# Two halves of the LSTM gates in the same PSUM columns, in all three groups

### What does this kernel compute?

```python
xW = jnp.einsum('ntd,dg->ntg', x, Wx) + b          # (2, 2048, 4*512)
def step(carry, xw_t):
    prev_h, prev_c = carry
    a = xw_t + prev_h @ Wh                         # (2, 512) @ (512, 2048)
    i = jax.nn.sigmoid(a[:, :Hdim])
    f = jax.nn.sigmoid(a[:, Hdim:2 * Hdim])
    o = jax.nn.sigmoid(a[:, 2 * Hdim:3 * Hdim])
    g = jnp.tanh(a[:, 3 * Hdim:])
    next_c = f * prev_c + i * g
    next_h = o * jnp.tanh(next_c)
    return ((next_h, next_c), next_h)
```

### What does the change do?

Each group's gates are cut in two halves (FOLD 2). Both halves are written to the same PSUM columns, the second half two rows below the first, with a stationary window moved by two columns. So a group takes 128, 64 and 64 PSUM columns, and a transpose reads those; each sum yields both halves. The rows of 4 steps fill a tile where it was 8, so the inputs are injected every 4 steps, in two halves. The matmuls of 256 and 128 columns become two each of 128 and 64. gc, pre and uv are laid out by group. The three order lists differ, and the input stores begin later in a chunk.

```diff
-INJECT = 8
+FOLD = (2, 2, 2)
-PE_ORDER = [(0, 0), (0, 1), (1, 1), (0, 2), (1, 0), (1, 2), (2, 2), (2, 1), (2, 0)]
-DVE_ORDER = [("tr", 0), ("tr", 1), ("sum", 0), ("sum", 1), ("tr", 2), ("mul", 0), ("sum", 2), ("cell", 0),
-             ("mul", 1), ("cell", 1), ("mul", 2), ("h", 0), ("high", 0), ("cell", 2), ("low", 0), ("high", 1),
-             ("h", 1), ("high", 2), ("low", 1), ("h", 2), ("low", 2)]
-ACT_ORDER = [("gates", 0), ("sig", 0), ("gates", 1), ("gates", 2), ("tanh", 0), ("tanh", 1), ("sig", 1),
+PE_ORDER = [(0, 0), (0, 1), (1, 1), (0, 2), (1, 0), (1, 2), (2, 1), (2, 2), (2, 0)]
+DVE_ORDER = [("tr", 0), ("sum", 0), ("tr", 1), ("sum", 1), ("mul", 0), ("tr", 2), ("cell", 0), ("mul", 1),
+             ("sum", 2), ("cell", 1), ("h", 0), ("high", 0), ("mul", 2), ("low", 0), ("cell", 2), ("h", 1),
+             ("high", 1), ("low", 1), ("high", 2), ("h", 2), ("low", 2)]
+ACT_ORDER = [("gates", 0), ("gates", 1), ("sig", 0), ("tanh", 0), ("gates", 2), ("tanh", 1), ("sig", 1),
...
+        def row_of(t, g, q):
+            if FOLD[g] == 2:
+                return 8 * (t % 4) + 2 * q
+            return 8 * (t % 8 // 2) + 2 * (t % 2)
...
-                        cols = GATES * NC * (hi - lo)
+                        cols = n * P // FOLD[g]
...
-                for g, (lo, hi) in enumerate(SLICES):
-                    for j in range(NJ):
-                        pe.matmul(ps8[32 * j:32 * j + 32, g, 0:(hi - lo) * P], pick[:, t // INJECT, :],
-                                  xg_of[:, j, lo:hi, :], start=True, stop=False,
-                                  tile_position=(0, 32 * j), skip_group_check=True)
+                for g in range(NG):
+                    f = FOLD[g]
+                    if t % (8 // f) == 0:
+                        for q in range(f):
+                            at = 2 * (f - 1) - 2 * q
+                            for j in range(NJ):
+                                pe.matmul(ps8[32 * j:32 * j + 32, g, 0:cols_of(g)],
+                                          pick[f][:, t // (8 // f), at:at + 32], fold_of(xg_of[:, j], g, q),
+                                          start=(q == 0), stop=False, tile_position=(0, 32 * j), skip_group_check=True)
...
-                    if t % INJECT == 0:
-                        wait_dve(pe, t - 1, *(("tr", g) for g in range(NG)))
+                    if any(t % (8 // f) == 0 for f in FOLD):
+                        wait_dve(pe, t - 1, *(("tr", g) for g in range(NG) if t % (8 // FOLD[g]) == 0))
...
-                                for j in range(NJ):
-                                    ins = pe.matmul(ps8[32 * j:32 * j + 32, g, 0:(hi - lo) * P],
-                                                    h_cols[:, k, t % INJECT, :],
-                                                    whm_of[:, k, part, j, lo:hi, :],
-                                                    start=False, stop=last, tile_position=(0, 32 * j),
-                                                    skip_group_check=True)
-                                    if last:
-                                        ins.then_inc(pe_gates[s], 1)
+                                for q in range(FOLD[g]):
+                                    window = H_AT - row_of(t, g, q)
+                                    for j in range(NJ):
+                                        ins = pe.matmul(ps8[32 * j:32 * j + 32, g, 0:cols_of(g)],
+                                                        h_cols[:, k, t % 2, window:window + 32],
+                                                        fold_of(whm_of[:, k, part, j], g, q), start=False,
+                                                        stop=last and q == FOLD[g] - 1, tile_position=(0, 32 * j),
+                                                        skip_group_check=True)
+                                        if last and q == FOLD[g] - 1:
+                                            ins.then_inc(pe_gates[s], 1)
...
+def cols_of(g):
+
+    return (SLICES[g][1] - SLICES[g][0]) * P // FOLD[g]
+
+
+def fold_of(strip, g, q):
+
+    lo, hi = SLICES[g]
+    if FOLD[g] == 1:
+        return strip[:, lo:hi, :]
+    if hi - lo == 2:
+        return strip[:, lo + q, :]
+    return strip[:, lo, q * (P // 2):(q + 1) * (P // 2)]
```

More of the change, by code:

```diff
@@ L53 @@
 XW_FIRST = 1
-STORE_FIRST = GROUP - INJECT
-PE_ORDER = [(0, 0), (0, 1), (1, 1), (0, 2), (1, 0), (1, 2), (2, 2), (2, 1), (2, 0)]
-DVE_ORDER = [("tr", 0), ("tr", 1), ("sum", 0), ("sum", 1), ("tr", 2), ("mul", 0), ("sum", 2), ("cell", 0),
-             ("mul", 1), ("cell", 1), ("mul", 2), ("h", 0), ("high", 0), ("cell", 2), ("low", 0), ("high", 1),
-             ("h", 1), ("high", 2), ("low", 1), ("h", 2), ("low", 2)]
-ACT_ORDER = [("gates", 0), ("sig", 0), ("gates", 1), ("gates", 2), ("tanh", 0), ("tanh", 1), ("sig", 1),
+STORE_FIRST = GROUP - 4
+H_AT = 32
+PE_ORDER = [(0, 0), (0, 1), (1, 1), (0, 2), (1, 0), (1, 2), (2, 1), (2, 2), (2, 0)]
[3 more added lines that the diff above has]
+ACT_ORDER = [("gates", 0), ("gates", 1), ("sig", 0), ("tanh", 0), ("gates", 2), ("tanh", 1), ("sig", 1),
              ("sig", 2), ("tanh", 2)]
@@ L86, in build @@
         identf = sb("identf", [P, P], F32)
-        pick = sb("pick", [P, GROUP // INJECT, 4 * INJECT], F32)
+        pick = {f: sb(f"pick{f}", [P, GROUP * f // 8, 32 + 2 * (f - 1)], F32) for f in sorted(set(FOLD))}
         ones = sb("ones", [1, P], F32)
@@ L123, in build @@
         turned_gates = work[:, 4096:4608]
[L124 to L128, removed]
+        h_cols = work[:, 4608:4864].bitcast(F16).rearrange("p (k t c) -> p k t c", k=NK, t=2)
+        pre_all = sb("pre_all", [P, NK * GATES * BATCH], F32)
+        gc_all = sb("gc_all", [P, NK * (GATES + 1) * BATCH], F32)
+        uv_all = sb("uv_all", [P, NK * 2 * BATCH], F32)
         tanh_c = sb("tanh_c", [P, NK, BATCH], F32)
@@ L204, in wait_dve, with group @@
             eng.wait_ge(dve_done[s], i * n_dve + max(DVE_ORDER.index(x) for x in instructions) + 1)
+        def group(g):
+            lo, hi = SLICES[g]
+            n, w = hi - lo, (hi - lo) * BATCH
+            return lo, hi, n, w, gc_all[:, lo * 10:hi * 10], pre_all[:, lo * 8:hi * 8], uv_all[:, lo * 4:hi * 4]
+        def row_of(t, g, q):
+            if FOLD[g] == 2:
+                return 8 * (t % 4) + 2 * q
+            return 8 * (t % 8 // 2) + 2 * (t % 2)
         block = ctx.enter_context(nc.Block())
@@ L266, in _ @@
             pool.memset(identf[:, :], 0.0).then_inc(consts, 1)
-            pool.memset(pick[:, :, :], 0.0).then_inc(consts, 1)
+            for made in pick.values():
+                pool.memset(made[:, :, :], 0.0).then_inc(consts, 1)
             pool.memset(ones[:, :], 1.0).then_inc(consts, 1)
-            pool.wait_ge(consts, 3)
+            pool.wait_ge(consts, 2 + len(pick))
             pool.affine_select(out=identf[:, :], in_=identf[:, :], compare_op=ALU.not_equal, fill=1.0,
                                base=0, pattern=[[-1, P]], channel_multiplier=1).then_inc(consts, 1)
-            pool.wait_ge(consts, 4)
+            pool.wait_ge(consts, 3 + len(pick))
             for b in range(BATCH):
-                for r in range(INJECT):
-                    pool.tensor_copy(pick[:, :, 4 * r + b],
-                                     identf[:, b * GROUP + r:(b + 1) * GROUP:INJECT]).then_inc(consts, 1)
+                for f, made in pick.items():
+                    for r in range(8 // f):
+                        row = (8 * r + 2) if f == 2 else 8 * (r // 2) + 2 * (r % 2)
+                        pool.tensor_copy(made[:, :, row + b],
+                                         identf[:, b * GROUP + r:(b + 1) * GROUP:8 // f]).then_inc(consts, 1)
             with pool.Fori(0, BATCH) as b:
@@ L370, in _ @@
                     for what, g in ACT_ORDER:
-                        lo, hi = SLICES[g]
+                        lo, hi, n, w, gc, pre, uv = group(g)
                         if what == "gates":
                             wait_dve(act, t, ("sum", g))
-                            act.activation(gc[:, lo:hi, 0:6], pre[:, lo:hi, 0:6], ACT.Tanh, scale=unscale_half)\
+                            act.activation(gc[:, 0:3 * w], pre[:, 0:3 * w], ACT.Tanh, scale=unscale_half)\
                                 .then_inc(done, 1)
@@ L377, in _ @@
                             wait_dve(act, t, ("sum", g))
-                            act.activation(gc[:, lo:hi, 8:10], pre[:, lo:hi, 6:8], ACT.Sigmoid, scale=unscale)\
+                            act.activation(gc[:, 4 * w:5 * w], pre[:, 3 * w:4 * w], ACT.Sigmoid, scale=unscale)\
                                 .then_inc(done, 1)
@@ L381, in _ @@
                             wait_dve(act, t, ("cell", g))
-                            act.activation(tanh_c[:, lo:hi, :], gc[:, lo:hi, 6:8], ACT.Tanh, scale=0.5)\
+                            act.activation(tanh_c[:, lo:hi, :].rearrange("p k b -> p (k b)"), gc[:, 3 * w:4 * w], ACT.Tanh,
+                                           scale=0.5)\
```

(52 more changed lines are left out.)

### What did one profiled run look like?

One profiled execution on the slowest core, in us unless ns is written; L12 is line 12 of the kernel. 1 busy time (PEld: TensorE's weight loads), 2 busy tenths in 40 slices (PEclk: granted clock), 3 DMA queues, 4 the chain that ended last, 5 costly groups with the idle time before them and its releaser, 6 DMA issues.

```text
span 7751.9 us, 478139 instructions
## 1 busy us (share of the span) xinstructions
PE 5547.4 (72%) x206857; PEld 4361.2 (56%) x206857; DVE 5876.0 (76%) x43694; ACT 2754.9 (36%) x18896; POOL 62.6 (1%) x38
## 2 busy tenths in 40 slices
PE   8866777776667777667777676677766677776666
PEld 4345555555555555555555555555555555555555
DVE  7977777777777777777777777777777777777777
ACT  2123333333333333333333333333333333333333
POOL 0100000000000000000000000000000000000000
PEclk9989999999999999999999999999999999999999
DMA  2000000000000000000000000000000000000000
GB/s 82 0 28 8 9 6 8 9 7 8 9 9 6 9 8 7 8 9 6 8 9 7 9 9 9 6 8 9 7 9 9 9 6 8 9 7 8 9 8 7
DMA packets 83020, 78.19 MB, mean 10 GB/s; under 512 B 69941, under 2 KB 69961, under 8 KB 79689
## 3 DMA queue, kind: packets, MB, share of 16 engines
q1 hardware_dynamic: 80674, 45.63, 2.2%
q10 hardware_dynamic: 40, 0.01, 0.0%
HBM read 19.94 MB, written 8.39 MB: 4 GB/s over the span
## 4 chain that ended last, share of the span: by engine, by line
DVE 52%; PE 44%; issue 3%; DMA 0%; ACT 0%; SPq 0%; DVEq 0%; ACTq 0%
PE ps L702 35%; DVE work L533 21%; DVE pre L537 8%; DVE gc L546 7%; DVE uv L542 5%; PE ps L661 4%; DVE work L561 3%; DVE work L557 2%; PE ps L615 2%; DVE work L550 2%; PE ps L650 1%; DVE pair_a L465 1%; PE ps L670 0%; DMA work<-in_x_dram 0%; DVE work L489 0%
## 5 line engine op out<-in xcount | busy, mean ns | idle before, releaser
L702 PE MATMUL ps<-wh_parts,work 128*32 128x256 f16 (+1 forms) x196608 | 4029.1, 238 | 1961.0 <-DVE work L561 1954.2
L702 PEld LDWEIGHTS ps<-wh_parts,work 128*32 128x32 f16 x196608 | 3565.9, 97 | 2674.1 <-DVE work L561 2541.0
L533 DVE STREAM_TRANSPOSE work<-ps 128x128 f32<-128x128 f32 (+1 forms) x6144 | 1985.1, 349 | 1617.6 <-PE ps L702 1616.9
L374 ACT ACTIVATE gc<-pre 128x6 f32<-128x6 f32 (+1 forms) x6144 | 1252.8, 204 | 4482.2 <-DVE pre L537 4482.2
L382 ACT ACTIVATE tanh_c<-gc 128x2 f32<-128x2 f32 (+1 forms) x6144 | 1219.5, 198 | 103.6 <-DVE gc L546 24.4
L561 DVE SCALAR_TENSOR_TENSOR work<-work 128x2 f16<-128x2 f32 (+1 forms) x6144 | 979.1, 159 | 70.8
L546 DVE SCALAR_TENSOR_TENSOR gc<-uv 128x2 f32<-128x2 f32 (+1 forms) x6144 | 961.7, 157 | 70.8
L557 DVE TENSOR_TENSOR work<-gc,tanh_c 128x2 f32<-128x2 f32 (+1 forms) x6144 | 974.6, 159 | 31.8 <-PE ps L670 24.0
L378 ACT ACTIVATE gc<-pre 128x2 f32<-128x2 f32 (+1 forms) x6144 | 963.0, 188 | 0.0
L550 DVE SCALAR_TENSOR_TENSOR work<-gc,tanh_c 128x2 f16<-128x2 f32 (+1 forms) x6144 | 961.5, 156 | 1.2
L542 DVE SCALAR_TENSOR_TENSOR uv<-gc 128x4 f32<-128x4 f32 (+1 forms) x6144 | 920.6, 150 | 0.0
(11 more groups left out here) (73 smaller groups left out, 840.4 us busy)
## 6 DMA issues: line engine op xcount, KB each, us to landing
work<-xT SPq DMA_DIRECT2D x66, 256.0 KB, 3.0
work<-in_x_dram SPq DMA_DIRECT2D x8, 1024.0 KB, 5.5
out_dram<-work SPq DMA_DIRECT2D x64, 128.0 KB, 2.3
wx_sb<-in_L_cond_Wh_dram SPq DMA_DIRECT2D x1, 4096.0 KB, 14.9
wx_sb<-in_L_cond_Wx_dram SPq DMA_DIRECT2D x4, 1024.0 KB, 4.9
wh_parts<-in_L_cond_W_f_dram SPq DMA_DIRECT2D x1, 1024.0 KB, 5.5
wh_parts<-in_L_cond_W_i_dram SPq DMA_DIRECT2D x1, 1024.0 KB, 7.9
wh_parts<-in_L_cond_W_h_dram SPq DMA_DIRECT2D x1, 1024.0 KB, 10.1
```

Of the source, the lines that this page charges most:

```text
L374: act.activation(gc[:, lo:hi, 0:6], pre[:, lo:hi, 0:6], ACT.Tanh, scale=unscale_half)\
L533: ins = dve.transpose(turned_gates[:, lo * P:lo * P + cols], ps8[:, g, 0:cols])
L702: ins = pe.matmul(ps8[32 * j:32 * j + 32, g, 0:(hi - lo) * P], h_cols[:, k, t % INJECT, :], whm_of[:, k, part, j, lo:hi, :], start=False, ...
```

### How long did it take before?

| | |
|---|---|
| time, median of 3 (lowest, highest) | 7759.68 us (7757.4, 7765.88) |
| profiled execution, its span | 7754.1 us, 7751.9 us |
| TensorE, matmuls busy | 5547.4 us, 72%, 206857 matmuls |
| TensorE, weight loads busy | 4361.2 us, 56% |
| VectorE busy | 5876.0 us, 76%, 43694 instructions |
| ScalarE busy | 2754.9 us, 36% |
| chain that ended last | VectorE 52%, TensorE 44%, issue 3% |
| granted TensorE clock | 0.99 of 2.4 GHz |

### Did it help?

Change in run time: +64.3%.

| | before | after |
|---|---|---|
| time, median, us | 7759.68 | 12748.85 (12737.65 to 12757.57) |
| ratio, 95% interval | | 1.643 (1.641 to 1.645) |
| span of the profiled execution, us | 7751.9 | 12749.9 |
| TensorE matmuls, and as many weight loads | 206857 | 421897 |
| share of "issue" in the chain that ended last | 3% | 27% |

The kernel became 64% slower: (12748.85 - 7759.68) / 2048 = 2.44 us more for each step, so about 5.9 us where it was 3.46.

What follows compares the result with a forecast made beforehand. The 2048 serial steps of the recurrence were taken to bound the kernel: -0.27 + 0.02 + 0.09 = -0.16 us a step, times 2048 = -330 us, plus 20 us for a slower pair rate, gave 7450 us, range 7220 to 7800.

Steps and rivals of the forecast that it cites:

- a serial loop of 3.46 us: Each recurrence step: 1.28 us of matmuls until the first group completes, then about 2.17 us of transposes through products to new h.
- the transposes shorten the chain by 0.27 us a step: Transposes before the sums: 298, 222 and 222 ns forecast; one instead of two ahead of the first sum, -0.27 us a step.
- 192 matmuls would go in the place of 96: Recurrent matmuls on TensorE: a pair every 7 to 8 ns, so the first group only 0.02 us later.
- a burst: Start of a step: four matmuls and eight loads out within 0.04 us, some 3.3 ns an instruction, taken as issue rate.
- just in time for its transpose: Third group's recurrent matmuls: at a pair every 7 to 8 ns, done just in time for that group's transpose.
- The injections' cost: Input injections every 4 steps instead of 8, overrunning the next step's start by 0.3 to 0.5 us: +0.09 us a step.
- The prediction's rival for the slower side: Recurrent matmuls: 64-column pair still 13.5 ns, last transpose waits 0.6 us, step +0.5 us, about 8800 us; slower overall 0.20.

### Why was the prediction wrong?

The main cause: TensorE's program reaches it in pages of 256 instructions of 64 bytes (the packets of DMA queue q8), and in these runs no faster, on average, than one in about 3.7 us. The change doubles the recurrent matmuls, each with its weight load, from 96 to 192 a step, about 411 instructions a step in all for 201, so a step of 3.46 us became one of 5.9 us. Shown by: gaps of 0.5 to 2.24 us that stand after exactly 128 or 256 matmuls and end 2.4 to 2.7 us after a page's transfer began; a page every 3.68 us where it was 4.36; and the kernel before with 96 matmuls of one column added a step in TensorE's idle time, which took 12,483 us against 7,766 with nothing else of the change, where 16 added ones took 7,850.

Point by point:

- That the step was a serial loop of 3.46 us, with 1.28 us of matmuls until the first transpose, was right for the kernel before; after the change it is mostly the supply of instructions that sets the step.
- That the transposes shorten the chain by 0.27 us a step was right in direction and too large. They took 317 and 250 ns for the forecast 298 and 222. With half of the recurrent matmuls left out of the changed kernel an ordinary step was 0.19 us shorter than before on average, 0.23 in the median, at a clock granted at 0.87. In the change itself none of it is visible, as the transposes wait for TensorE.
- **The step that failed: that 192 matmuls would go in the place of 96, a pair of matmul and weight load every 7 to 8 ns.** The prediction saw that the change pays only if matmuls issue twice as fast, and answered it by a burst. At the start of a step twelve instructions were out in 0.04 us, 3.3 ns each, and it took that for the rate at which a whole step's could go. It is the rate of a burst of instructions that are there already, and the kernel before shows its end: 0.11 us after the start they were still the same twelve, four matmuls and eight weight loads. The rate that counts over many steps is that of the instructions' supply, 3.68 us for 256, which is 14.4 ns an instruction or 28.8 ns for a pair. That pages exist could be read from the profile of before: its q8, 27.31 MB in 1667 packets, is close to twice 206857 instructions of 64 bytes and so nearly all TensorE's program. That tells that the demand would double, from a page in 4.36 us; it does not tell that the supply ends at 3.7 us.
- Even with its page there, a pair of 64 columns took 10 ns, not 7 to 8: 128 of them in 1.50 us with about 0.21 for the last. The prediction had the third group's matmuls ready just in time for its transpose. They stand 112 pairs behind the first group's, so at 10 ns they would be complete 1.13 us after it, while with half of the matmuls left out the third transpose began 0.98 us after the first. By this estimate about 0.15 us of the gain would have gone; no run shows it without the limit on pages.
- The injections' cost was about right, though their length was not. The forecast was a length of 1.01 us as before and 0.09 us a step. In the kernel with half of the matmuls left out they took 1.42 us on average, up to 1.9 where the clock was low, and each made the steps 0.43 us longer, 0.11 a step.
- The clock was not in the forecast. It was granted at 0.84 on average, but the number of matmuls in 10 us hardly follows it (347 on average at the full clock, 324 at 0.7 of it or less), the pages came at the same interval in kernels granted 0.77, 0.84 and 0.97, and the kernel with only the first group folded lost 12.8% at 0.97. It may add a few per cent; it is not the cause of the loss.
- The prediction's rival for the slower side had the direction and a wrong mechanism: a pair of 64 columns at 13.5 ns, 8800 us. With its page there the pair took 10 ns. Removing every matmul of 64 columns, by folding the first group alone, still took 8,763 us.

The row for the end of the burst, recurrent matmuls of the kernel before (window, length, TensorE busy with matmuls and number, with weight loads and number, clock, DMA share, GB/s):

```profile
4003.97:4004.08 0.11, 0.10 (x4) 0.10 (x8) 1.00 0.19 74
```

### What carries over to other kernels?

Count TensorE's instructions in a period of the loop, weight loads too, and divide by 256: if that many pages times about 3.7 us is over the period, the kernel is bound by the supply of its program, however idle engines and DMA look. For the other engines no run here shows such a limit. "Issue" gaps after a constant number of instructions, in the middle of a run without waits, are its mark. Cutting a matmul into two shorter ones with the same columns can only be free below that limit, and a short burst in a trace says nothing of it.

### What did the runs show of the hardware that was not expected?

- A program page of 16.4 KB took about 1.1 us to transfer, yet pages came no faster than one in 3.68 to 3.74 us on average, in three kernels whose granted clocks were 0.77, 0.84 and 0.97, at 3% DMA use. Where TensorE waited for a page, the next transfer began about 1.1 us after TensorE had entered a page, and TensorE entered that next page about 2.4 us after its transfer had begun, so 1.3 us after it had ended. What happens in the 1.1 and the 1.3 us is not known from these runs.
- The limit is sharp: 16 matmuls of one column more a step cost 84 us, 96 cost 4717 us.
- TensorE's granted clock was lower even where pages were hardly waited for: in the kernel with half of the recurrent matmuls left out, issue had 7% of the chain, and the clock was granted at 0.87 where the kernel before had 0.99.
